# First cross-attention front reordered, its heads stored batch by batch, and wide queries projected in three one-pass products

### What does this kernel compute?

```python
x = x + L0_attn(layernorm(x))     # scan block: conv, silu, softplus, h = a*h + bx, gate, W_out
# L0_xattn: 16 heads of 8 channels over the context
qh, kh, vh = split_heads(q @ w_q + b_q), split_heads(ctx @ w_k + b_k), split_heads(ctx @ w_v + b_v)
attn = einsum(softmax(einsum(qh, kh) / sqrt(8)), vh)      # (B, H, S, 8)
x = x + attn.reshape(B, -1, 128) @ w_0 + b_0              # rows mixed across heads: the reshuffle
...                                # local attention with feed-forward, causal attention
# L1_xattn: 16 heads of 64 channels over the context ("wide")
q, k, v = q_in @ Wq + bq, ctx @ Wk + bk, ctx @ Wv + bv
x = x + einsum(softmax(einsum(q, k) / 8), v) @ Wo + bo
...                                # product with the signs of a weight
```

### Which lines change?

Front: some steps of the scan are put ahead of context steps that stood before them in an engine's order (the third split of keys on DVE goes behind the softplus; the logarithm ahead of the keys on ACT; the query's transposes and copy ahead of the last values). The first quad's keys and values are loaded two batches before the front ends, and its queries alone after the queries are stored. Narrow stage: the value bias is added by GpSimd batch by batch, each batch's heads are stored while the next runs, 14 of 16 tiles are gathered before the stage ends, and the output product is done in three pieces. Wide stage: folded weights and hidden rows are split once into a high and a low fp32r part, and each projection becomes three fp32r products in place of one fp32 product; GpSimd copies the head's bias and its two parts in two instructions.

```diff
         klo = [s.sb(f"klo{i}", [P, KT, P], F32R) for i in range(2)]
-        a_head = s.sb("a_head", [P, P + 1])
+        a_head = s.sb("a_head", [P, 2, P], F32R)
+        a_bias = s.sb("a_bias", [P, 1])
+        a_parts = s.sb("a_parts", [P, HEADS, 2, P], F32R)
+        h_parts = s.sb("h_parts", [P, 2, TILES * P], F32R)
+        a_rounded, a_split = s.sem("a_rounded"), s.sem("a_split")
+        h_rounded, h_split = s.sem("h_rounded"), s.sem("h_split")
         query = s.sb("query", [P, 2 * P])
...
                 wait(pool, q_taken, m)
-                pool.tensor_copy(a_head[:, :], A[:, m % HEADS, :]).then_inc(a_copied, 1)
+                pool.tensor_copy(a_bias[:, :], A[:, m % HEADS, P:P + 1]).then_inc(a_copied, 1)
+                pool.tensor_copy(a_head[:, :, :], a_parts[:, m % HEADS, :, :]).then_inc(a_copied, 1)
...
                     pool.memset(t[:, KEYS:KEYS + 1].bitcast(F32), 0.0).then_inc(pad_cleared, 1)
+            pool.wait_ge(a_split, 1)
             for m in range(LAST + 1):
...
-                pe.wait_ge(a_copied, m + 1)
+                pe.wait_ge(a_copied, 2 * m + 2)
                 if isinstance(m, int) and m < 3:
...
                     pe.wait_ge(plo_ready, (2 * m - 5) * NG + 3)
-                pe.matmul(q_ps, a_head[:, 0:P], hT[:, bass.ds(b * (2 * P), 2 * P)], start=True, stop=True)\
-                    .then_inc(q_product, 1)
+                hhi, hlo = (h_parts[:, i, bass.ds(b * (2 * P), 2 * P)] for i in range(2))
+                pe.matmul(q_ps, a_head[:, 0, :], hhi, start=True, stop=False)
+                pe.matmul(q_ps, a_head[:, 1, :], hhi, start=False, stop=False)
+                pe.matmul(q_ps, a_head[:, 0, :], hlo, start=False, stop=True).then_inc(q_product, 1)
...
                 turn_context(0, 0, j, None)
+            pe.wait_ge(h_split, 1)
             project(0, 0)
...
                 wait(act, qlo_ready, m)
-                act.activation(query[:, :], q_ps, ACT.Identity, bias=a_head[:, P:P + 1]).then_inc(q_taken, 1)
+                act.activation(query[:, :], q_ps, ACT.Identity, bias=a_bias[:, :]).then_inc(q_taken, 1)
...
+            act.activation(a_parts[:, :, 0, :], A[:, :, 0:P], ACT.Copy).then_inc(a_rounded, 1)
+            act.activation(h_parts[:, 0, :], hT[:, :], ACT.Copy).then_inc(h_rounded, 1)
             for j in range(NG):
...
+            dve.wait_ge(a_rounded, 1)
+            dve.tensor_tensor(a_parts[:, :, 1, :], A[:, :, 0:P], a_parts[:, :, 0, :], ALU.subtract).then_inc(a_split, 1)
+            dve.wait_ge(h_rounded, 1)
+            dve.tensor_tensor(h_parts[:, 1, :], hT[:, :], h_parts[:, 0, :], ALU.subtract).then_inc(h_split, 1)
             for j in range(NG):
...
         front(nc, g, d, name, qd, kd, vd, dh, scale, quads)
-        heads_out = so.sb("heads_out", [P, TILES, P])
-        narrow_heads(nc, g, name, quads, heads_out, dh)
-        reshuffled_output(nc, g, name, heads_out, d[name + "_w_0"], d[name + "_b_v"], dh)
+        shuffle = Shuffle(nc, so, name, d[name + "_w_0"], d[name + "_b_v"], dh)
+        narrow_heads(nc, g, name, quads, shuffle, dh)
+        reshuffled_output(nc, g, name, shuffle)
+class Shuffle:
+    def __init__(self, nc, s, name, wo, bv, dh):
+        self.memory = nc.dram_tensor(name + "_shuffle", (BATCHES, HEADS, 2, P, dh), F32, kind="Internal").ap()
+        self.dh, self.wo, self.bv = dh, wo, bv
+        self.heads_out = s.sb("heads_out", [P, TILES, P])
+        self.rows = s.sb("rows", [P, TILES, P])
+        self.wo_sb = s.sb("out_wo", [P, P])
+        self.bv_rows = s.sb("bv_rows", [P, P])
+        self.w_loaded, self.biased = s.sem("out_w_loaded"), s.sem("biased")
+        self.spread, self.gathered = s.sem("spread"), s.sem("gathered")
+        self.last_gathered, self.last_spread = s.sem("last_gathered"), s.sem("last_spread")
+    def load(self, sp):
+        sp.dma_start(self.bv_rows[:, :], self.bv.partition_broadcast(P)).then_inc(self.w_loaded, 16)
+        sp.dma_start(self.wo_sb[:, :], self.wo).then_inc(self.w_loaded, 16)
+    def store(self, sp, b, heads, done):
+        c = slice(heads.start * self.dh, heads.stop * self.dh)
+        for q in range(2):
+            sp.dma_start(self.memory[bass.ds(b, 1), heads, q].rearrange("b h p e -> p (b h) e"),
+                         self.heads_out[:, bass.ds(2 * b + q, 1), c].rearrange("p t (h e) -> p (t h) e", e=self.dh))\
+                .then_inc(done, 16)
+    def gather(self, sp, tiles, done):
+        flat = self.memory.rearrange("b h q p e -> (b h q p e)").rearrange("(t p c) -> p t c", p=P, c=P)
+        sp.dma_start(self.rows[:, tiles, :], flat[:, tiles, :]).then_inc(done, 16)
...
     def load(self, sp, b, j):
+        self.load_keys(sp, b, j)
+        self.load_queries(sp, b, j)
+    def load_queries(self, sp, b, j):
+        for i in range(2):
+            row = 64 * i + SHIFT_ROWS
+            for part, copies in ((0, 3), (1, 2), (2, 1)):
+                sp.dma_start(self.qstack[j][row:row + copies * self.dh, i, :, :], self.qd[0:copies, j, i, bass.ds(b, 1)])\
+                    .then_inc(self.loaded[j], 16)
+                row += copies * self.dh
+    def load_keys(self, sp, b, j):
...
                              .to_broadcast([copies, 1, self.dh, 2 * KEYS])).then_inc(done, 16)
-                sp.dma_start(self.qstack[j][rows, i, :, :], self.qd[0:copies, j, i, bass.ds(b, 1)]).then_inc(done, 16)
                 row += copies * self.dh
...
                 k = b % PARTS_HELD
+                if b == B - 2:
+                    sp.wait_ge(high_ready, 3)
+                    sp.wait_ge(value_taken, 2 * G + 1)
+                    sp.wait_ge(quads.cleared, 2 * QUADS + 1)
+                    quads.load_keys(sp, 0, 0)
                 if b + 2 < B:
...
                     .then_inc(q_stored, 16)
+            sp.wait_ge(q_stored, 3 * 16)
+            quads.load_queries(sp, 0, 0)
             for k in range(2):
...
                 sp.wait_ge(k_stored[k], 3 * 16 * B // PARTS_HELD)
-            sp.wait_ge(q_stored, 3 * 16)
-            sp.wait_ge(quads.cleared, 2 * QUADS + 1)
-            quads.load(sp, 0, 0)
...
             dve.tensor_scalar(v[:, :], chain, b_dt, None, ALU.add).then_inc(v_ready, 1)
-            split(3)
             dve.wait_ge(e_ready, 1)
...
             dve.wait_ge(delta_ready, 1)
+            split(3)
...
+            norm_scalar(act, tiles(h0), tiles(sq), st, steps, 1)
+            copy_context(0)
             act.wait_ge(kv_loaded, KV_LOADS * 16)
             order_weights(act, wk, wk_raw, wk_ordered)
-            copy_context(0)
-            norm_scalar(act, tiles(h0), tiles(sq), st, steps, 1)
             take_keys(0)
...
             act.activation(e[:, :], e[:, :], ACT.Exp, scale=-1.0).then_inc(e_ready, 1)
+            act.wait_ge(e_ready, 1)
+            act.activation(u[:, :], e[:, :], ACT.Ln, bias=1.0).then_inc(log_ready, 1)
             take_keys(3)
             round_keys(3)
-            act.wait_ge(e_ready, 1)
-            act.activation(u[:, :], e[:, :], ACT.Ln, bias=1.0).then_inc(log_ready, 1)
             take_values(3)
...
             round_keys(7)
-            take_values(7)
             act.wait_ge(hq_transposed, 1)
             act.activation(hT[:, :], chain, ACT.Copy).then_inc(hqT_ready, 1)
+            take_values(7)
...
             product(0, w_low[:, :], xa, 112).then_inc(low_product, 1)
-            value_products(2)
             pe.wait_ge(low_ready, 1)
             product(0, w_up[0:64, :], low[0:64, :]).then_inc(v_product, 1)
+            value_products(2)
             transposes(3)
...
                 transposes(b)
-                key_products(b)
                 if b == 6:
...
                     last.then_inc(out_product, 1)
+                key_products(b)
                 value_products(b)
...
             key_products(7)
-            value_products(7)
             pe.wait_ge(hq_ready, 1)
             transpose_tokens(g, pe, tiles(hq), 0, hq_transposed)
+            value_products(7)
             pe.wait_ge(q_loaded, Q_LOADS * 16)
...
-def narrow_heads(nc, g, name, quads, heads_out, dh):
+def narrow_heads(nc, g, name, quads, shuffle, dh):
...
         STEPS = 2 * KT
-        out_f = heads_out[:, :, :].rearrange("p t c -> p (t c)")
+        out_f = shuffle.heads_out[:, :, :].rearrange("p t c -> p (t c)")
         block = ctx.enter_context(nc.Block())
...
                 pool.memset(lows[i][:, :, :], 0.0).then_inc(lows_cleared, 1)
+            pool.wait_ge(shuffle.w_loaded, 32)
+            def add_bias(b, cols):
+                pool.tensor_tensor(shuffle.heads_out[:, 2 * b:2 * b + 2, cols], shuffle.heads_out[:, 2 * b:2 * b + 2, cols],
+                                   shuffle.bv_rows[:, cols].unsqueeze(1).to_broadcast([P, 2, cols.stop - cols.start]),
+                                   ALU.add).then_inc(shuffle.biased, 1)
+            for b in range(BATCHES - 1):
+                pool.wait_ge(mix_divided, (b + 1) * QUADS)
+                add_bias(b, slice(0, P))
```

(78 more changed lines are left out.)

### Where does the old version spend its time?

The page is one execution under the profiler, slowest core; times in us unless marked ns, Lnnn a source line. Parts: engine busy times, 40 slices in busy tenths (PEclk is TensorE's granted clock), DMA queues, the critical chain, the costliest instruction groups (busy, mean ns, idle before and its releaser), DMA issues. The chain is left out here.

```text
span 3448.4 us, 64279 instructions
## 1 busy us (share of the span) xinstructions
PE 3068.7 (89%) x20932; PEld 2304.6 (67%) x20932; DVE 2372.0 (69%) x4294; ACT 1989.0 (58%) x4282; POOL 446.2 (13%) x560
## 2 busy tenths in 40 slices
PE   7589999998288878887799999999999999999996
PEld 4323333333245535545699999999989999999995
DVE  5778888885266546765477777777767777777775
ACT  6447667776156636753355665555655565555563
POOL 3100000000133213310110110101101111010010
PEclk9779999999589979998799999999999999999998
DMA  5422111110400000010100000000000000000000
GB/s 172 149 56 53 46 45 49 50 48 15 39 1 0 7 16 1 0 34 1 29 0 10 1 0 11 0 10 1 0 11 0 10 1 0 1 0 0 0 0 15
DMA packets 149031, 76.42 MB, mean 22 GB/s; under 512 B 101026, under 2 KB 139580, under 8 KB 148860
## 3 DMA queue, kind: packets, MB, share of 16 engines
q1 hardware_dynamic: 148860, 74.36, 8.6%
HBM read 52.77 MB, written 21.17 MB: 21 GB/s over the span
## 5 line engine op out<-in xcount | busy, mean ns | idle before, releaser
L521 DVE TENSOR_TENSOR L_xattn_heads_plo<-banks,L_xattn_heads_phi 128x512 fp32r<-128x512 f32 (+1 forms) x1024 | 555.0, 583 | 327.6 <-ACT L_xattn_heads_phi L458 327.5
L458 ACT ACTIVATE L_xattn_heads_phi<-banks 128x512 fp32r<-128x512 f32 (+1 forms) x1024 | 470.4, 519 | 281.8 <-PE banks L352 281.5
L1318 DVE TENSOR_REDUCE L_xattn_heads_peaks<-banks 128x1 f32<-128x802 f32 x512 | 493.1, 988 | 102.0 <-PE banks L1185 98.0
L534 DVE TENSOR_REDUCE L_xattn_heads_peak<-banks 128x1 f32<-128x1024 f32 (+1 forms) x512 | 482.9, 982 | 105.6 <-PE banks L334 105.2
L1299 ACT ACTIVATE L_xattn_heads_probsT<-banks 128x512 f32<-128x512 f32 (+1 forms) x832 | 433.8, 600 | 180.7 <-PE banks L1234 175.9
L377 PE MATMUL banks<-L_xattn_heads_phi,L_xattn_heads_khi 128*128 128x256 f32 (+1 forms) x1664 | 509.0, 306 | 0.0
L482 ACT ACTIVATE L_xattn_heads_probs<-banks,L_xattn_heads_shift 128x1024 f32<-128x1024 f32 (+1 forms) x512 | 472.4, 935 | 35.9 <-DVE L_xattn_heads_shift L542 35.1
L352 PE MATMUL banks<-ident,L_xattn_heads_probs 128*128 128x128 f32 (+1 forms) x3328 | 476.8, 275 | 2.8 <-DVE L_xattn_heads_plo L521 2.8
L379 PE MATMUL banks<-L_xattn_heads_phi,L_xattn_heads_klo 128*128 128x256 f32 (+1 forms) x1664 | 468.3, 281 | 0.0
L378 PE MATMUL banks<-L_xattn_heads_plo,L_xattn_heads_khi 128*128 128x256 f32 (+1 forms) x1664 | 467.9, 281 | 0.0
L332 PE MATMUL banks<-L_xattn_heads_chi,L_xattn_heads_qhi 128*128 128x512 f32 (+1 forms) x1024 | 367.7, 359 | 19.1 <-DVE L_xattn_heads_clo L527 11.3
(11 more groups left out here) (358 smaller groups left out, 4627.1 us busy)
## 6 DMA issues: line engine op xcount, KB each, us to landing
L_xattn_keys<-front_parts SPq DMA_DIRECT2D x24, 400.2 KB, 4.8
L_xattn_kstack<-L_xattn_keys SPq DMA_DIRECT2D x64, 150.1 KB
L_xattn_values<-front_values SPq DMA_DIRECT2D x8, 936.0 KB, 3.7
L_xattn_values<-L_xattn_values SPq DMA_DIRECT2D x32, 234.0 KB
L_xattn_kstack<-L_xattn_keys SPq DMA_DIRECT2D x64, 100.1 KB
front_raw<-in_ctx_dram SPq DMA_DIRECT2D x8, 768.0 KB
L_xattn_heads_raw<-in_ctx_dram SPq DMA_DIRECT2D x8, 768.0 KB
L_xattn_kstack<-L_xattn_keys SPq DMA_DIRECT2D x64, 50.0 KB
```

The costliest lines, as they stand in the source:

```text
L458: act.activation(turned_into(phi, k, q, j), turned_group(turned[j], j), ACT.Copy)\
L521: dve.tensor_tensor(turned_into(plo, k, q, j), turned_group(turned[j], j), turned_into(phi, k, q, j), ALU.subtract).then_inc(plo_ready, 1)
L534: ins = dve.tensor_reduce(peak[:, q, i:i + 1], score[:, c0:c1], AX.X, ALU.max)
L1318: dve.tensor_reduce(peaks[parity][:, 2 * q + i, c % 2:c % 2 + 1], half[c % 2][:, :, 0:WINDOW_KEYS], AX.XY, ALU.max).then_inc(chunk_taken, 1)
```

### How fast was the old version?

| | before |
|---|---|
| time, median of 3 | 3446.1 us (3434.44 to 3446.76) |
| the profiled execution: its time, its span | 3450.12 us, 3448.4 us |
| busy, whole span | PE 89%, DVE 69%, ACT 58%, POOL 13% |
| PE busy in 100 to 200 us, granted clock | 59.49 us, 0.70 |
| PE busy in 2000 to 2400 us, granted clock | 396.06 us of 400, 1.00 |
| exponential of the scan's softplus ends (ACT L980) | 72.85 us |
| the step ahead of the comparison (DVE L873, 128x2048) | 1.22 us |
| first quad's loads are issued (SP) | 164.70 to 174.34 us |
| last division of the narrow stage starts | 852.88 us |

### What happened to the run time?

New time over old: 0.9832, so faster.

The changed kernel takes 3386.95 us (median; 3381.54 to 3389.32) against 3445.91 us before: ratio 0.9832, 95% interval 0.982 to 0.9844, 59 us less. The profiled execution took 3389.28 us, its span is 3387.6 us.

The account below looks back on a forecast made before the run. The work in all three places was taken to sit on the path that sets the end, with TensorE 99% busy in the wide stage; savings of 36 + 23 + 11 = 70 us gave 3376 us, range 3352 to 3402.

Parts of the forecast that it names:

- The three places of the sum: Reshuffle after the narrow stage, front and wide stage: 36 + 23 + 11 = 70 us saved, adding up.
- its 23: Front: about 12 us from the softplus chain, some 10 from earlier query transposes and quad keys, together put at 23 us.
- their 47: Reshuffle after the narrow stage and wide stage: 36 us and 11 us saved.
- The prediction's 36 us: After the narrow stage's last division: 36 us off by storing, gathering and multiplying most of the output earlier.
- its estimate of 15 us for what stays: After the last division: two stores, a two-tile gather, a quarter of the product and landings remain, 15 us.
- 12 us for a shorter softplus: Front's scan: key split moved behind, comparison run while GpSimd idles, about 12 us saved.
- some 10 for earlier queries and keys: End of the front: earlier query transposes and first quad keys save some 10 us, part perhaps taken back.
- One line under them: Front: between exponential and softplus, DVE was said to wait 8.7 us for a later batch's keys.
- The way it could have ended slower: Wide stage: GpSimd copies or weight loads hold TensorE 0.6 us longer per head, 77 us lost, 3464 us; chance of slower 0.02.

Follow-up runs that it names:

- the sixth: Changed kernel with four extra VectorE additions, one after the other, between the reshuffle's last residual addition and the local stage: 3395.15 us, ratio 0.9849.

### Why was the prediction right?

The time of 3387 us lies inside the predicted 3352 to 3402, 59 us faster instead of 70. The three places of the sum did gain, in the way that was said, and the misses in part cancel: between the two profiled executions the front gave 7.4 us less than its 23, and stages that the sum left out took 6.5 us more, while the reshuffle and the wide stage gave 5.2 us more than their 47.

**The main cause: the reshuffle left the critical path.** Before, everything stood still for 53.5 us between the last division of the narrow stage and the next norm: loads, a bias addition, sixteen stores in a row of 1.35 us each, a gather, and then all transposes and products. Afterwards this takes 12.9 us, since all but a quarter of the last batch is stored while TensorE works and three quarters of the output product run before the last gather has landed. With the old reshuffle put back alone the stretch took 52.4 us and the kernel 3420.6 us, 33.7 us more by the medians (38.3 us by the spans of the two profiled executions). The prediction's 36 us was a little low for the stretch (40.5 us): with its estimate of 15 us for what stays it counted on 51 us before, where the stretch took 53.5, and 12.9 us stayed.

**The front: right pieces, one step overlooked.** The prediction took 12 us for a shorter softplus and some 10 for earlier queries and keys, 23 us in its sum; that is one more than the two together, though the context's stream was to take some back. The front lost 15.6 us.
- The early load of the first quad was worth 11.0 us: from the last query part to the first product of the narrow stage pass 8.7 us instead of 19.7, and 19.7 again with the early load alone undone. That is about what was taken for queries and keys together; the earlier query transposes show next to nothing of their own (from the scan's start to the last query part 55.2 us, 55.5 before).
- The softplus: the 12 us were right, exponential to softplus end went from 24.5 to 12.1 us. One line under them was misread: of the 8.7 us for which VectorE waited for the keys (to 76.40 us) only 3.6 lay behind the exponential, which ended at 72.85; with 2.8 us for the split and the 6.3 by which the comparison was slow they make up the 12. What the prediction left out: the key split moved behind the softplus comes back for 2.8 us before the scan, so that from the exponential to the scan pass 23.1 us instead of 33.0, 9.9 us less.
- The step that failed in the front: the prediction let the softplus begin when it began before. The exchange on TensorE that puts delta's product ahead of the third batch's values leaves ScalarE's order as it was, and there the copies of those values stand ahead of the absolute value of delta. ScalarE waited 7.1 us for them and the exponential ended 5.6 us later. This can be read in the old order: before, ScalarE copied the input of delta's product (`front_low`) while TensorE did the value products, and copied the values from 60.59 us while TensorE made delta:

```profile
58.61 3.06 PE L1034 MATMUL banks<-front_wv,front_ctxT 128*128 128x128 f32 x26
58.81 1.88 ACT L975 ACTIVATE front_low<-banks 112x2048 f32<-112x2048 f32 x1 [0.69 <-PE banks L1041]
60.59 1.71 ACT L947 ACTIVATE front_values<-banks 128x512 f32<-128x512 f32 x4
61.60 3.70 PE L1041 MATMUL banks<-front_low,front_w_up 64*128 64x512 f32 x8
```

With this exchange alone undone the exponential ended at 71.2 us instead of 78.4, and the narrow stage began 7.3 us sooner; the kernel took 3381.2 us, which is not clear of the changed kernel's spread. 2.2 us of the 7.3 were there ahead of the exchanged work; from the end of ScalarE's copy of `front_low` to the end of the exponential the exchange costs 5.1 us (17.3 us with it, 12.2 without it and 12.2 before). By one more execution, most of this is TensorE's clock and not the order: with the exchange TensorE waits 1.97 us for the copy, and in five of six profiled executions the product for delta behind that wait ran at a mean granted clock of 0.73 to 0.50, so partly or wholly at 1.2 GHz, in 4.96 to 7.17 us. In the sixth the clock stayed at 1.00 (2.4 GHz), the product took 3.70 us, and the exchange cost 1.9 us (14.0 against 12.2). Why the clock fell in five of them and not in the sixth is open.

The scan's gain at the end of the front was 4.6 us with the exchange (last query part at 161.33 us before, 156.74 after). Without it the last query part ended at 149.31 us, 12.0 sooner than before; 1.7 us of that were there ahead of the exchange, so about 10 us is an estimate of what the scan's part was worth.

**The comparison beside GpSimd.** The 128x2048 comparison took 7.52 us before, and ended 1.1 us after GpSimd's last clearing (84.10 to 86.86 us); with GpSimd idle it took 1.23 us after. The Trainium skill, page SBUF — State Buffer, section Who interferes with whom, says that a tensor_scalar, as this comparison is, can take the port pair that VectorE shares with GpSimd, and that whoever comes second waits for the whole instruction of the other. This case's trace agrees, by the two durations above; it shows besides that the comparison waited out more than one instruction of GpSimd, since it began at 80.42 us and the last clearing at 84.10.

**The wide stage: right, for slightly other reasons.** The prediction saw 0.16 us to be saved in each of 128 heads, counted 0.11 of it, 14 us, since the change of types might cost something at the output product, and took off 3 us for the two splits at the stage's start: 11 us. With the fp32 projection put back alone the wide stage was 10.8 us longer and the kernel 12.2 us. Between the two profiled executions it lost 11.7 us. The trace shows 0.08 us saved per head (0.44 against 0.52 us; for 128 heads 10 us), because the first of the three products takes 0.21 us and not 0.12, while the output product takes no longer than before; the last microsecond of the 10.8 to 11.7 is not traced. And the splits cost nothing, since they run while the first context rows are on their way (from the issue of that load to the first projection 13.5 us after, 13.7 before).

**What the sum left out.** The stages between, whose code is the same, took 755.8 us instead of 749.3 in the profiled executions, which takes 6.5 us of the gain back. The difference lies in the second half of the local stage, where the granted clock was lower. Windows of 50 us at the same distance from the start of that stage, first before, then after:

```profile
1356.12:1406.12 50.00, 43.23 (x225) 27.07 (x224) 34.44 (x60) 33.51 (x81) 17.06 (x8) 0.97 0.00 1
1406.12:1456.12 50.00, 43.27 (x229) 26.92 (x229) 36.02 (x58) 36.64 (x90) 21.74 (x10) 0.97 0.00 0
1456.12:1506.12 50.00, 43.85 (x237) 27.45 (x236) 32.79 (x58) 31.47 (x88) 10.92 (x5) 0.97 0.00 1
```
```profile
1300.01:1350.01 50.00, 44.03 (x217) 28.23 (x217) 33.66 (x56) 32.74 (x81) 18.12 (x9) 0.90 0.00 1
1350.01:1400.01 50.00, 43.39 (x213) 26.53 (x211) 36.01 (x58) 34.28 (x80) 21.11 (x10) 0.91 0.00 0
1400.01:1450.01 50.00, 45.50 (x229) 29.30 (x229) 30.57 (x52) 30.11 (x82) 11.53 (x6) 0.88 0.00 1
```

With TensorE busy for 43 to 46 of 50 us in all six, the granted clock is 0.97 before and 0.88 to 0.91 after: more of the time at 1.2 GHz instead of 2.4. In a second profiled execution of the same changed kernel these stages took 755.8 us again, and with the fp32 projection put back, which leaves their start where it was, 755.7. With the other parts undone one at a time they started 6 us sooner, 10 us later and 41 us later, and took 751.1, 747.4 and 749.2 us; a pause of 9.3 us ahead of them made them 2.4 us shorter. In all eight the length follows TensorE's busy time on the same instructions, from 747.4 us with 593.9 busy to 755.8 with 604.9. So they are not slower by the change's own instructions, which are not there, but what picks a good or a bad pattern of the clock stays open. Whole times of the changed kernel lie from 3380.1 to 3390.8 us in eight executions, which is wider than the 8.4 us between the shortest and the longest of these stretches.

**The way it could have ended slower** did not come. It was to be 0.6 us more of TensorE in every head, by the second copy on GpSimd or by the added weight loads. TensorE waited for GpSimd's copies in two heads, 4.9 us together, and just so before the change; and the stage took 1743 to 1744 us in every profiled execution of the new projection but one of 1747, against 1755 before.

### What carries over to other kernels?

A stretch in which one engine after another waits for a round trip through memory is worth more than a busy engine: look for what can be stored, gathered and multiplied before the last piece is there. When an instruction is moved forward on one engine, look at what the consumers of the instruction that it overtook do next: in a fixed order of another engine the delayed result may stand ahead of the one that was hurried, and the engine on which the order changed may now have a gap where it had work. And read a gain in the stretch where it was made as well as in the total, since stages that are left alone can move by as much as a smaller part of the change.

### What did the runs show of the hardware?

Stages with the same instructions took between 747.4 and 755.8 us in step with TensorE's granted clock (0.88 to 0.86 in the mean): its busy time on the same 2699 instructions went from 593.9 to 604.9 us, ScalarE's stayed within 404.0 to 404.4. The Trainium skill, page TensorE: Matmul & The Clock Gate, Part 1, says that the gate runs free and does not start anew with a kernel, so that the same kernel can differ from one execution to the next. The whole times agree (3380.1 to 3390.8 us for one kernel, with a mean granted clock of 0.947 and 0.949 in the two shortest executions and 0.944 and 0.945 in the two longest); the two profiled executions of the changed kernel do not show it, with 755.78 and 755.77 us for this stretch.
